# Moving three PSUM evacuations, one output store and three transposes to other steps of a scan loop

## The chip, the core and the metric

The program runs on one NeuronCore of a Trainium2 chip. The metric is the device time of one execution in microseconds, as the median of several executions. The engines work in parallel and meet at semaphores: PE (TensorE, matrix products), DVE (VectorE), ACT (ScalarE), POOL (GpSimd) and SP (SyncE, which here issues DMA transfers). Each engine runs its own instruction list strictly in the order in which it is written, so a wait holds up everything behind it on that engine.

## The reference, cut to what matters

The network has four layers on an input of 2 x 96 x 48 x 48, all in float32. The change touches only the selective scan of layer 0:

```python
phi = jnp.exp(-jnp.cumsum(dA, axis=3))
dbx = dlt[..., None] * jnp.swapaxes(b, 2, 3)[:, :, None] * xs[..., None]
h = phi * jnp.cumsum(dbx / (phi + 1e-12), axis=3)
y = jnp.einsum('bkdln,bknl->bkdl', h, c) + Ds[None, :, :, None]
```

There are 2 images x 192 channels = 384 rows (three tiles of 128 partitions), 4 scan directions `k`, 2304 positions and 16 states `n` for each row. `h` is computed as a linear recurrence along the positions, h = decay * h + input, once for each state, and `y` sums over the states. The directions are the image by rows, by rows backwards, by columns, and by columns backwards; the four results are added up.

## The kernel before

`l0_scan` (L586) does this. Its work is cut into U = 36 **units** `u`: 4 directions x 3 segments of 768 positions x 3 row tiles, in that order from outermost to innermost. A unit has N = 16 **steps** `n`, one for each state, so J = 576 steps `j = 16u + n` in all. Steps are named below by their `n` within the unit, as `b_r(8)`; the helper calls of a neighbouring step of another unit are said so. Every engine has a hand-written loop over the steps:

- **DVE** (L783 and after) runs `b_r(0)`, and then for each j first `b_r(j+1)` (L796, it multiplies a piece made by ACT with the product of v and B that PE left in two PSUM banks) and then the scan of j (L814). So the list is ... `b_r(7)`, scan(6), `b_r(8)`, scan(7), `b_r(9)` ... The semaphore `s_scan` counts finished scans.
- **ACT** loops over j with the decay for the scan lagging by LAG = 4: e = j - 4. In one iteration it waits until `s_scan` is e (that is, until the scan of step e-1 is finished), does the decay of e in the 256 columns of PSUM that two steps share (`shared_part`, L873), then the remaining 512 columns of step e+1 (`own_part`, L873), on even e a small copy `carry` (L895), and at the end `tanh(j)` (L882), which `b_r(j)` needs four steps later. In between lie the extra calls that this case is about.
- **PE** loops over j: `turn` at the three steps of TURN, then `v_b(j+1)` (L743, 24 small products that `b_r(j+1)` reads; it waits until `b_r(j)` is done, since the two banks are there once), and on even n `add_y` (L765) for a pair of steps, which sums the output in PSUM. `add_y` of a unit's first pair comes at n = 6. In units of directions 1 to 3 the `add_y` of the pairs from n = 10 on are followed by a product with the identity that adds the sum so far (L770).
- **POOL** multiplies h with C (`times_c`, L843), and makes images for `v_b` (L830). **SP** loads S, dlt, v and C.

Two chains of extra work run beside this:

1. *The transpose of v for the next unit.* It has three parts. `turn(u+1, part)` (PE, L754) writes a part to the one bank PV, and `empty(u+1, part)` (ACT, L889) copies it to SBUF. `turn` of part 1 waits until `empty` of part 0 has freed the bank, and that of part 2 waits for `empty` of part 1. The parts of PE's list are at n = 4, 7, 10 (TURN); those of ACT's list at n = 8, 11, 14 (EMPTY), because of LAG this is e = 4, 7, 10. In 35 of the 36 units there is such a next unit.
2. *The store of the finished unit's output.* `store(u-1)` (ACT, L866 in the directions 0 to 2, L869 in direction 3) copies 768 columns from PSUM at n = 9 of unit u (e = 5). `add_y` of the first pair of unit u waits for it (`s_evac`).

Both chains' ACT calls stand between the shared decay and the own decay of an iteration.

Of the kernel before, what the change touches and what calls it, by code (L numbers as in the profile page):

```python
# [585 lines left out]
def l0_scan(nc, a, ps, ident, Y, BC, na, d):  # L586
    with ExitStack() as ctx:
# [1 line left out]
        G = N // 2  # L589
        NR, NH, NHP, NG, NI = 6, 3, 3, 3, 11  # L590
        LATE, LAG = 5, 4
        TURN, EMPTY, STORE = (4, 7, 10), (LAG + 4, LAG + 7, LAG + 10), LAG + 5
        dlt, S = (sb(n, [128, 2, 2, SEG]) for n in ("dlt", "S"))
        v = sb("v", [128, SEG])
        vT = sb("vT", [128, 2, 6, 128])
# [20 lines left out]
        U = T * K * NSEG  # L616
# [3 lines left out]
        def place(u):  # L620
            ks, t = divmod(u, T)
            return t, ks // NSEG, ks % NSEG * SEG
# [26 lines left out]
        def so_far(u):  # L649

            t, k, c0 = place(u)
            return scan_order(Y[:, t, :], k)[:, c0 // W:(c0 + SEG) // W, :]
# [15 lines left out]
        def own_part(e):  # L668

            return slice(0, BANK) if e % 2 == 0 else slice(MID, SEG)  # L670

        def shared_part(e):

            return slice(BANK, SEG) if e % 2 == 0 else slice(0, MID)
# [6 lines left out]
        def column(j):  # L681

            u, n = divmod(j, N)
            t, k, _ = place(u)
            c = (t * K + k) * N + n
            return slice(c, c + 1)
# [4 lines left out]
        @block.sync  # L691
        def _(sp):
            def loads(u):
                t, k, c0 = place(u)
                i = u % 2
                if u:
                    sp.wait_ge(s_turn, 3 * u)
                vc = L - SEG - c0 if k % 2 else c0
                sp.dma_start(v[:, :], d["v"][t * K + k, :, vc:vc + SEG]).then_inc(s_v, 16)
                if u >= 2:  # L700
                    sp.wait_ge(s_scan, (u - 1) * N + 1)
                for tile, name in ((S, "S"), (dlt, "dlt")):
                    src = d[name][t * K + k].rearrange("(s p) c -> p s c", s=2)[:, :, c0:c0 + SEG]
                    for x in range(2):
                        sp.dma_start(tile[64 * x:64 * x + 64, i, :, :], src).then_inc(s_in[i], 16)

            sp.dma_start(places[:, :, :], a["places"]).then_inc(s_places, 16)
            loads(0)
            sp.dma_start(Ds[:, :, :], a["Ds"]).then_inc(s_ds, 16)
            for p in range(J // 2):  # L710
                u, g = divmod(p, G)
                t, k, c0 = place(u)
                if p >= NG:
                    sp.wait_ge(s_hc, p - NG + 1)
                for s in range(2 if t == 1 else 1):
                    for x in range(2):
                        sp.dma_start(cb[64 * x:64 * x + 64, p % NG, s, :],
                                     d["cf"][k, 2 * t + s, 2 * g + x, c0:c0 + SEG].unsqueeze(0).to_broadcast([64, SEG])
                                     ).then_inc(s_cb[p % NG], 16)
                if g == (0 if u == 0 else 1) and u + 1 < U:  # L720
                    loads(u + 1)
            for i in range(2):
                sp.wait_ge(s_in[i], 16 * NLOAD * U // 2)
            sp.wait_ge(s_v, 16 * U)
            for i in range(NG):
                sp.wait_ge(s_cb[i], c_loads(max(range(i, J // 2, NG))))
# [59 lines left out]
        def _(dve):  # L786
# [12 lines left out]
            for j in range(J):  # L799
                u, n = divmod(j, N)  # L800
                g, s = divmod(n, 2)
                t, _, c0 = place(u)
                if j + 1 < J:
                    b_r(j + 1)
                dve.wait_ge(s_own, j + 1)
                dve.wait_ge(s_shared, j + 1)
                dve.wait_ge(s_r, j + 1)
                if j // 2 >= NH:
                    dve.wait_ge(s_hc, j // 2 - NH + 1)
                    dve.wait_ge(s_last, j // 2 - NH + 1)  # L810
                if c0:
                    dve.wait_ge(s_last, (u - T) * G + g + 1)
                init = last[:, t, g, s:s + 1] if c0 else 0.0
                dve.tensor_tensor_scan(h[:, j // 2 % NH, s, :], da[j % 2], r[:, j % NR, :], init, ALU.mult, ALU.add  # L814
                                       ).then_inc(s_scan, 1)
# [39 lines left out]
        @block.scalar  # L855
        def _(act):
            act.wait_ge(s_init, 1)

            def store(u):
                t, k, _ = place(u)  # L860
                act.wait_ge(s_y, (u + 1) * G)
                if u:
                    act.wait_ge(s_evac, u)
                src = y_all.rearrange("p (r c) -> p r c", c=W)
                if k < K - 1:
                    act.activation(so_far(u), src, ACT.Copy).then_inc(s_evac, 1)  # L866
                else:
                    act.wait_ge(s_dsum, 1)
                    act.activation(so_far(u), src, ACT.Identity, scale=0.5, bias=dsum[:, t:t + 1]).then_inc(s_evac, 1)  # L869

            def decay(e, part, done):
                u, s = e // N, e % 2
                act.activation(da[e % 2][:, part], dlt[:, u % 2, s, part], ACT.Exp, scale=na[:, 0, column(e)]  # L873
                               ).then_inc(done, 1)

            def tanh(j):
                u, n = divmod(j, N)
                if n == 0:
                    act.wait_ge(s_in[u % 2], (u // 2 + 1) * (16 * NLOAD))
                if j >= NR:  # L880
                    act.wait_ge(s_scan, j - NR + 1)
                act.activation(r[:, j % NR, :], S[:, u % 2, n % 2, :], ACT.Tanh, bias=floor[:, :],  # L882
                               scale=na[:, 1, column(j)]).then_inc(s_tanh, 1)

            def empty(u, part):
                act.wait_ge(s_turn, 3 * u + part + 1)
                if u >= 2 and part == 0:
                    act.wait_ge(s_vb, (u - 1) * N)
                act.activation(vT[:, u % 2, 2 * part:2 * part + 2, :].rearrange("p c x -> p (c x)"), ps[:, PV:PV + 256],  # L889
                               ACT.Copy).then_inc(s_vt, 1)  # L890

            def carry(p):

                act.wait_ge(s_scan, 2 * p + 2)
                act.activation(last[:, place(p // G)[0], p % G, :], h[:, p % NH, :, SEG - 1], ACT.Copy  # L895
                               ).then_inc(s_last, 1)

            for part in range(3):
                empty(0, part)
            act.wait_ge(s_in[0], 16 * NLOAD)  # L900
            decay(0, own_part(0), s_own)
            for j in range(J + LAG):
                u, n = divmod(j, N)
                e = j - LAG
                if e >= 0:
                    if e:
                        act.wait_ge(s_scan, e)
                    decay(e, shared_part(e), s_shared)
                    if n == STORE and 0 < u < U:
                        store(u - 1)  # L910
                    if n in EMPTY and u + 1 < U:
                        empty(u + 1, EMPTY.index(n))
                    if e + 1 < J:
                        if (e + 1) % N == 0:
                            act.wait_ge(s_in[(e + 1) // N % 2], ((e + 1) // N // 2 + 1) * (16 * NLOAD))
                        decay(e + 1, own_part(e + 1), s_own)
                    if e and e % 2 == 0:
                        carry(e // 2 - 1)
                elif n in EMPTY and u + 1 < U:
                    empty(u + 1, EMPTY.index(n))  # L920
                if j < J:
                    tanh(j)
            carry(J // 2 - 1)
            store(U - 1)
            act.wait_ge(s_evac, U)
            act.wait_ge(s_last, J // 2)
# [1596 lines left out]
```

## Time and profile before

| what | us |
|---|---|
| median of 3 runs (2948.89 to 2967.28) | 2955.43 |
| the profiled execution | 2948.89 |
| its span, first to last instruction | 2947.0 |
| stage of the scan loop, first to last scan | about 346.8 to 1982 |
| DVE busy over the whole span | 2387.3 (81%) |
| PE busy over the whole span | 2192.8 (74%) |
| ACT busy over the whole span | 1630.6 (55%) |

"Busy" is the time in which an engine has an instruction in work. Matmuls are pipelined and their ends are modelled, so PE's share is rough. "Idle before" is what an engine waited ahead of an instruction, and the name behind the arrow is what it waited for. The granted clock is that of TensorE as a share of 2.4 GHz.

### The profile page before, as it was taken

The numbers are of one execution on the slowest core, as the hardware profiler recorded it, in microseconds if no ns is written. First come the engines' busy times: TensorE is split into PE (matmuls) and PEld (weight loads), VectorE is DVE, ScalarE is ACT, GpSimd is POOL, SyncE is SP. The second block draws the span as 40 slices with busy tenths as digits, with TensorE's granted clock in tenths as the row PEclk, the third lists the DMA queues.
The fourth block names the chain that finished last, engine by engine and source line by source line (L and its number), as shares of the span: only waits on it lengthen the run. The fifth ranks groups of instructions, "written<-read, shape, count | busy, mean of one in ns | idle before, by whom it ended". The sixth has DMA issues, their size and how long they took to land. (4 is left out here: it accounts for less than half of the span.)

```text
span 2947.0 us, 81072 instructions
## 1 busy us (share of the span) xinstructions
PE 2192.8 (74%) x35284; PEld 1281.5 (43%) x35284; DVE 2387.3 (81%) x1941; ACT 1630.6 (55%) x2709; POOL 1553.1 (53%) x653
## 2 busy tenths in 40 slices
PE   6765366676677767777777777778985999799579
PEld 3442244444444444444444444434442555355444
DVE  5659689899898989899989889986787777699720
ACT  1646478778777777777777777863230000363220
POOL 0225578779686868788787868764000000198000
PEclk9976599999898999999999999998997999899689
DMA  1166654636546455546364554525005453100360
GB/s 48 82 197 267 211 142 131 168 108 165 142 119 157 119 148 136 136 126 167 106 168 123 138 130 132 153 77 191 0 1 142 114 129 98 43 8 8 82 88 24
DMA packets 149634, 348.19 MB, mean 118 GB/s; under 512 B 47611, under 2 KB 56704, under 8 KB 144288
## 3 DMA queue, kind: packets, MB, share of 16 engines
q1 hardware_dynamic: 148192, 338.88, 42.4%
q8 instruction: 278, 4.55, 0.7%
q10 hardware_dynamic: 1088, 4.13, 0.6%
q14 instruction: 76, 0.62, 0.1%
HBM read 245.73 MB, written 57.29 MB: 103 GB/s over the span
## 5 line engine op out<-in xcount | busy, mean ns | idle before, releaser
L843 POOL TENSOR_TENSOR l0c_hc<-l0c_cb,l0c_h 128x1536 f32<-128x1536 f32 x288 | 996.3, 3459 | 383.7 <-DVE l0c_h L814 374.3
L743 PE MATMUL ps<-l0c_img,l0c_vT 64*64 64x64 f32 x27648 | 576.4, 229 | 460.9 <-DVE l0c_r L796 393.5
L873 ACT ACTIVATE ps<-l0c_dlt,l0b_na 128x512 f32<-128x512 f32 (+1 forms) x1152 | 637.6, 577 | 370.1 <-DVE l0c_h L814 366.2
L743 PEld LDWEIGHTS ps<-l0c_img,l0c_vT 64*64 64x64 f32 x27648 | 501.8, 141 | 634.9 <-issue 590.1
L814 DVE TENSOR_TENSOR_SCAN l0c_h<-ps,l0c_last,l0c_r 128x768 f32<-128x768 f32 x384 | 696.7, 1814 | 2.9 <-ACT ps L873 1.9
L796 DVE SCALAR_TENSOR_TENSOR l0c_r<-l0c_r,ps 128x768 f32<-128x768 f32 x576 | 540.7, 939 | 149.7 <-PE ps L743 141.2
L882 ACT ACTIVATE l0c_r<-l0c_S,l0c_floor,l0b_na 128x768 f32<-128x768 f32 x576 | 585.6, 1017 | 0.0
L765 PE MATMUL ps<-l0c_hc,l0c_places 128*64 128x256 f32 (+1 forms) x2304 | 494.7, 553 | 6.8 <-POOL l0c_hc L843 3.4
L814 DVE TENSOR_TENSOR_SCAN l0c_h<-ps,l0c_r 128x768 f32<-128x768 f32 x192 | 336.2, 1751 | 0.7 <-issue 0.4
L1549 PE MATMUL ps<-l_prod,l_wa 128*96 128x384 f32 (+1 forms) x888 | 291.9, 492 | 25.5 <-DVE l_prod L1466 25.5
L830 POOL TENSOR_TENSOR l0c_img<-l0b_BC,l0c_places 128x768 f32<-128x768 f32 x192 | 283.3, 1478 | 7.7 <-DMA l0c_places<-in_places 7.7
L765 PEld LDWEIGHTS ps<-l0c_hc,l0c_places 128*64 128x64 f32 x2304 | 153.3, 149 | 227.0 <-issue 200.2
L1549 PEld LDWEIGHTS ps<-l_prod,l_wa 128*96 128x96 f32 (+1 forms) x888 | 146.5, 165 | 170.4 <-issue 161.9
L173 POOL MEMSET l2g_pad<- 96x224 f32 (+1 forms) x8 | 1.8, 269 | 326.5 <-SPq L124 326.4
L1690 PE MATMUL ps<-l_rows,l_diag 128*128 128x384 f32 x468 | 159.5, 503 | 16.0 <-DMA l_rows<-l2g_pad 11.2
L1619 POOL TENSOR_TENSOR l_accp<-l_accp,l_prod 128x1152 f32<-128x1152 f32 x54 | 142.4, 2638 | 29.2 <-ACT l_prod L1638 21.8
L1466 DVE TENSOR_TENSOR l_prod<-l_turned,l_other 128x2304 f32<-128x2304 f32 (+1 forms) x48 | 122.6, 2558 | 40.6 <-PE ps L1549 38.1
L1670 DVE SCALAR_TENSOR_TENSOR ps<-l_rows,net_kern,ps 128x1152 f32<-128x1152 f32 x105 | 149.4, 1423 | 3.7
L1690 PEld LDWEIGHTS ps<-l_rows,l_diag 128*128 128x128 f32 x468 | 90.8, 195 | 84.2 <-issue 11.8
L430 PE MATMUL ps<-l0s_P,l0e_w_up 128*128 128x512 f32 (+1 forms) x144 | 75.4, 662 | 68.5 <-DVE l0s_dl L541 66.6
L1275 DVE SCALAR_TENSOR_TENSOR l0f_acc<-l0f_pad,l_c,l0f_acc 128x1152 f32<-128x1152 f32 x72 | 102.2, 1419 | 2.5
L754 PE MATMUL ps<-net_ident,l0c_v 128*64 128x128 f32 x864 | 77.7, 302 | 29.8 <-DMA l0c_v<-v 27.3
(272 smaller groups left out, 2157.8 us busy)
## 6 DMA issues: line engine op xcount, KB each, us to landing
l0c_cb<-cf SPq DMA_DIRECT2D x768, 192.0 KB, 3.9
l0c_S<-S SPq DMA_DIRECT2D x72, 384.0 KB, 5.6
l0c_dlt<-dlt SPq DMA_DIRECT2D x72, 384.0 KB, 7.8
l_other<-l_p SPq DMA_DIRECT2D x22, 864.0 KB, 6.0
dlt<-l0s_dl SPq DMA_DIRECT2D x36, 384.0 KB, 2.3
v<-l0s_vv SPq DMA_DIRECT2D x36, 384.0 KB, 2.3
S<-l0s_So SPq DMA_DIRECT2D x36, 384.0 KB, 3.0
l0c_v<-v SPq DMA_DIRECT2D x36, 384.0 KB, 4.6
```

The costliest lines, as they stand in the source:

```text
L743: mm = pe.matmul(ps[64 * x:64 * x + 64, o:o + 64], vT[rows, u % 2, c, 64 * s:64 * s + 64], img[rows, q % NI, x, c, :], start=True, stop=True)
L765: mm = pe.matmul(ps[64 * s:64 * s + 64, lo:hi], places[:, 0, :], hc[:, p % NHP, s, lo - PY:hi - PY], start=(g == 0), stop=(g == G - 1))
L796: dve.scalar_tensor_tensor(rj, rj, 1.0, blocks(j), ALU.add, ALU.mult).then_inc(s_r, 1)
L814: dve.tensor_tensor_scan(h[:, j // 2 % NH, s, :], da[j % 2], r[:, j % NR, :], init, ALU.mult, ALU.add).then_inc(s_scan, 1)
L830: pool.tensor_tensor(img[:, q % NI, :, :, :].rearrange("p n c t -> p (n c) t"), rows.to_broadcast([128, 12, 64]), places[:, k % 2, :].unsq ...
L843: pool.tensor_tensor(hc[:, p % NHP, :, :], rows, h[:, p % NH, :, :], ALU.mult).then_inc(s_hc, 1)
L873: act.activation(da[e % 2][:, part], dlt[:, u % 2, s, part], ACT.Exp, scale=na[:, 0, column(e)]).then_inc(done, 1)
L882: act.activation(r[:, j % NR, :], S[:, u % 2, n % 2, :], ACT.Tanh, bias=floor[:, :], scale=na[:, 1, column(j)]).then_inc(s_tanh, 1)
L1549: mm = pe.matmul(ps[0:C, o:o + CH], wa[0:height, i, :], prod[0:height, n % NPR, c * CH:(c + 1) * CH], start=(i == 0), stop=(i == PT - 1))
L1619: pool.tensor_tensor(accp[:, tl, :], accp[:, tl, :], prod[:, g % NPR, :], ALU.add).then_inc(s_ptap, 1)
L1670: ins = dve.scalar_tensor_tensor(sums, src, kern[:, tl, tap:tap + 1], sums, ALU.mult, ALU.add)
L1690: mm = pe.matmul(ps[:, o:o + CH], diag[:, tl, i, :], rows[:, tl, dy + 8 * c:dy + 8 * c + 8, dx:dx + W], start=(i == 0), stop=(i == NPE - 1))
```

## The change

The steps at which the extra calls are made are other ones, and in ACT's iteration these calls stand behind both decays and the carry, just before `tanh(j)`; the order of `store` and `empty` within an iteration plays no part, since they never fall on the same step. PE's `turn` parts go to n = 5, 7, 9, ACT's `empty` parts to n = 11, 13, 15 (e = 7, 9, 11), and the store to n = 10 (e = 6). Nothing is computed otherwise, and the numbers of instructions stay the same.

```diff
@@ -589,7 +589,7 @@
         G = N // 2
         NR, NH, NHP, NG, NI = 6, 3, 3, 3, 11
         LATE, LAG = 5, 4
-        TURN, EMPTY, STORE = (4, 7, 10), (LAG + 4, LAG + 7, LAG + 10), LAG + 5
+        TURN, EMPTY, STORE = (5, 7, 9), (11, 13, 15), LAG + 6
         dlt, S = (sb(n, [128, 2, 2, SEG]) for n in ("dlt", "S"))
         v = sb("v", [128, SEG])
         vT = sb("vT", [128, 2, 6, 128])
@@ -906,18 +906,16 @@
                     if e:
                         act.wait_ge(s_scan, e)
                     decay(e, shared_part(e), s_shared)
-                    if n == STORE and 0 < u < U:
-                        store(u - 1)
-                    if n in EMPTY and u + 1 < U:
-                        empty(u + 1, EMPTY.index(n))
                     if e + 1 < J:
                         if (e + 1) % N == 0:
                             act.wait_ge(s_in[(e + 1) // N % 2], ((e + 1) // N // 2 + 1) * (16 * NLOAD))
                         decay(e + 1, own_part(e + 1), s_own)
                     if e and e % 2 == 0:
                         carry(e // 2 - 1)
-                elif n in EMPTY and u + 1 < U:
+                if n in EMPTY and u + 1 < U:
                     empty(u + 1, EMPTY.index(n))
+                if n == STORE and 0 < u < U:
+                    store(u - 1)
                 if j < J:
                     tanh(j)
             carry(J // 2 - 1)
```

## Rows read from the trace of the kernel before

**Rows 1.** The page's costliest groups, DVE: count, busy, mean ns, idle before, releaser.

```profile
L814 DVE TENSOR_TENSOR_SCAN l0c_h<-ps,l0c_last,l0c_r 128x768 f32<-128x768 f32 x384 | 696.7, 1814 | 2.9 <-ACT ps L873 1.9
L796 DVE SCALAR_TENSOR_TENSOR l0c_r<-l0c_r,ps 128x768 f32<-128x768 f32 x576 | 540.7, 939 | 149.7 <-PE ps L743 141.2
```

**Rows 2.** Timeline of DVE, undisturbed: start us, duration us, instruction.

```profile
699.21 1.82 DVE L814 TENSOR_TENSOR_SCAN l0c_h<-ps,l0c_last,l0c_r 128x768 f32<-128x768 f32 x1
700.93 0.94 DVE L796 SCALAR_TENSOR_TENSOR l0c_r<-l0c_r,ps 128x768 f32<-128x768 f32 x1
701.78 1.82 DVE L814 TENSOR_TENSOR_SCAN l0c_h<-ps,l0c_last,l0c_r 128x768 f32<-128x768 f32 x1
```

**Rows 3.** Timeline of DVE, b_r(8) with idle time before: first, last of 26.

```profile
368.88 0.95 DVE L796 SCALAR_TENSOR_TENSOR l0c_r<-l0c_r,ps 128x768 f32<-128x768 f32 x1 [2.26 <-PE ps L743]
...
1956.61 0.95 DVE L796 SCALAR_TENSOR_TENSOR l0c_r<-l0c_r,ps 128x768 f32<-128x768 f32 x1 [0.26 <-PE ps L743]
```

**Rows 4.** The same for b_r(6): the first of 16.

```profile
410.36 0.95 DVE L796 SCALAR_TENSOR_TENSOR l0c_r<-l0c_r,ps 128x768 f32<-128x768 f32 x1 [5.14 <-PE ps L743]
```

**Rows 5.** The same for b_r(12): first, last of 27.

```profile
778.91 0.95 DVE L796 SCALAR_TENSOR_TENSOR l0c_r<-l0c_r,ps 128x768 f32<-128x768 f32 x1 [0.51 <-PE ps L743]
...
1968.01 0.95 DVE L796 SCALAR_TENSOR_TENSOR l0c_r<-l0c_r,ps 128x768 f32<-128x768 f32 x1 [1.00 <-PE ps L743]
```

**Rows 6.** The same for b_r(10): the first of two.

```profile
958.57 0.95 DVE L796 SCALAR_TENSOR_TENSOR l0c_r<-l0c_r,ps 128x768 f32<-128x768 f32 x1 [1.57 <-PE ps L743]
```

**Rows 7.** Timeline around 1169 us (unit 18), DVE's scan(3) and ACT's n = 8.

```profile
1167.31 1.75 DVE L814 TENSOR_TENSOR_SCAN l0c_h<-ps,l0c_r 128x768 f32<-128x768 f32 x1
...
1169.09 0.48 ACT L873 ACTIVATE ps<-l0c_dlt,l0b_na 128x256 f32<-128x256 f32 x1 [0.47 <-DVE l0c_h L814]
1169.51 0.37 ACT L889 ACTIVATE l0c_vT<-ps 128x256 f32<-128x256 f32 x1
```

**Rows 8.** Timeline of ACT in units 18 and 28: stores, both decays, carry, tanh.

```profile
1172.02 0.79 ACT L866 ACTIVATE l_Z<-ps 128x768 f32<-128x768 f32 x1
...
1176.66 1.09 ACT L873 ACTIVATE ps<-l0c_dlt,l0b_na 128x256 f32<-128x256 f32 x2 [2.33 <-DVE l0c_h L814]
1177.70 0.19 ACT L895 ACTIVATE l0c_last<-l0c_h 128x2 f32<-128x2 f32 x1
1177.79 1.01 ACT L882 ACTIVATE l0c_r<-l0c_S,l0c_floor,l0b_na 128x768 f32<-128x768 f32 x1
...
1628.07 1.55 ACT L869 ACTIVATE l_Z<-ps,l0c_dsum 128x768 f32<-128x768 f32 x1
```

**Rows 9.** Timeline of PE and DVE, unit 18: turn, v_b(11); v_b(12), b_r(12), v_b(13).

```profile
1185.95 0.66 PE L754 MATMUL ps<-net_ident,l0c_v 128*64 128x128 f32 x8
1187.61 0.93 PE L743 MATMUL ps<-l0c_img,l0c_vT 64*64 64x64 f32 x48 [1.00 <-DVE l0c_r L796]
...
1191.69 0.93 PE L743 MATMUL ps<-l0c_img,l0c_vT 64*64 64x64 f32 x48
1192.76 0.95 DVE L796 SCALAR_TENSOR_TENSOR l0c_r<-l0c_r,ps 128x768 f32<-128x768 f32 x1 [1.12 <-PE ps L743]
...
1193.86 0.93 PE L743 MATMUL ps<-l0c_img,l0c_vT 64*64 64x64 f32 x48 [1.24 <-DVE l0c_r L796]
```

**Rows 10.** Windows: length, busy of PE, PEld, DVE, ACT, POOL, granted clock, DMA, GB/s.

```profile
1170.00:1175.00 5.00, 1.24 (x48) 1.00 (x48) 2.56 (x3) 4.23 (x7) 2.58 (x1) 0.89 0.56 143
1175.00:1181.00 6.00, 5.89 (x103) 3.86 (x106) 4.25 (x3) 3.29 (x7) 3.45 (x1) 0.52 0.08 30
```

**Rows 11.** Timeline of PE and DVE at the low clock: v_b(7), b_r(7), turn; b_r(12).

```profile
1175.11 1.56 PE L743 MATMUL ps<-l0c_img,l0c_vT 64*64 64x64 f32 x48 [1.21 <-DVE l0c_r L796]
...
1176.80 0.95 DVE L796 SCALAR_TENSOR_TENSOR l0c_r<-l0c_r,ps 128x768 f32<-128x768 f32 x1 [0.16 <-PE ps L743]
...
1179.21 1.07 PE L754 MATMUL ps<-net_ident,l0c_v 128*64 128x128 f32 x8
...
1647.98 0.95 DVE L796 SCALAR_TENSOR_TENSOR l0c_r<-l0c_r,ps 128x768 f32<-128x768 f32 x1 [2.64 <-PE ps L743]
```

## What I expected, before the result was known

> **What bounds the kernel now.** I read the page's groups first: in the scan loop DVE scans 576 times and runs `b_r` 576 times, it almost never waits before a scan (2.9 us for the 384 of the larger form), and it waits 149.7 us in all before `b_r`, nearly always for PE's `v_b` [rows 1]. Then the timeline of DVE: undisturbed, one scan follows another after 701.78 - 699.21 = 2.57 us, with `b_r` between them, which starts 0.10 us before the scan's modelled end (699.21 + 1.82 = 701.03, against 700.93) [rows 2]. So DVE sets the pace: 576 x 2.57 = 1480 of the roughly 1635 us of this stage, and each microsecond that DVE waits is a microsecond of the program. I sorted the waits of DVE's timeline by step. Four steps hold most: `b_r(8)` 35.9 us in 26 units [rows 3], `b_r(6)` 36.0 us in 16 units [rows 4], `b_r(12)` 23.1 us in 27 units [rows 5], and `b_r(2)`, which nothing here touches. `b_r(10)` waited in two units only, 2.6 us in all [rows 6]. ACT and PE have slack on the average, so the question is not how much work they have but whether one of their calls is moved behind something that DVE waits for.
>
> **The change, part by part.** Nothing is added or removed; all the cost is in the order. I walk through each moved call with one question: what does its engine wait for ahead of it, and which `b_r` is behind it?
>
> *The empties and the turns.* Now `empty` of part 0 stands in ACT's n = 8, where ACT has waited for scan(3) only: scan(3) ends at 1167.31 + 1.75 = 1169.06, the shared decay starts at 1169.09, `empty` at 1169.51 [rows 7]. PE needs it for `turn` of part 1, ahead of `v_b(8)`, that is for `b_r(8)`, which DVE reaches after scan(6). That is three scans of slack. After the change this `empty` is in ACT's n = 11, which begins with the wait for scan(6), and comes after both decays. But `turn` of part 1 is still ahead of `v_b(8)` in PE's list, and `b_r(8)` is the very next instruction on DVE after scan(6). The slack is gone: all that lies between is now exposed. Behind that `turn` are queued `v_b(8)` and with it `b_r(8)`, scan(7) and all of DVE. The same at part 2: `empty` of part 1 is in ACT's n = 13, behind the wait for scan(8); `turn` of part 2 at n = 9 is ahead of `v_b(10)`, and `b_r(10)` follows scan(8) directly.
>
> The chain from the end of the scan: hand-over to ACT 0.03 [rows 7], both decays until the next ACT call 1177.70 - 1176.66 = 1.04 [rows 8], `empty` 0.37 [rows 7], hand-over to PE 0.15 (`b_r(12)` ends at 1193.71, `v_b(13)` starts at 1193.86) and `turn` 0.66 [rows 9], from the start of `v_b` to that of `b_r` 1192.76 - 1191.69 = 1.07 [rows 9]. Sum 3.32. Undisturbed, `b_r` would have begun 0.10 before the scan's end, so the wait is **3.42 us**. At `b_r(10)`: 35 units x 3.42 = 119.7 us.
>
> *The store.* It goes from ACT's n = 9 to n = 10, behind the wait for scan(5), and now delays ACT's n = 11. From the end of scan(5): 0.03 + 1.04, carry 0.19, store 0.79 (directions 0 and 1) or 1.55 (direction 3; I take it for 2 as well, which also writes by columns), `tanh` 1.01 [rows 8]. ACT begins n = 11 at +3.06 or +3.82, later than scan(6) ends (+2.57), and from there it is 3.29 to `b_r(8)`, which would have begun at 2.57 - 0.10 = +2.47. The wait is 3.88 or 4.64 us. Of the 35 units, unit 0 has no store (3.42), 18 have the short one and 16 the long: 3.4 + 18 x 3.88 + 16 x 4.64 = 147.5 us. PE's own wait for the store, at `add_y` of the first pair, ends at +2.05 or +2.81, and the `empty` that PE needs next ends only at 3.06 + 1.04 + 0.37 = +4.47 or +5.23, so this wait lies in the cover of that one. Were the cover gone, `v_b(8)`, undisturbed at 2.47 - 1.07 = +1.40, would be late by 0.65 or 1.41 us plus `add_y` in each unit.
>
> Together 267 us. Off go the waits now at these two steps, 35.9 + 2.6, which are for the same `v_b` and are over sooner, and some 10 us because I added ACT's durations though consecutive calls overlap by about 0.1. **Net 219 us** at the full clock.
>
> *The turn of part 0* goes from ahead of `v_b(5)` to ahead of `v_b(6)`. There it is no longer covered by PE's wait for `b_r`, but by what slack is left: nothing in an undisturbed unit, its own 0.66 [rows 9] in the 16 units where `b_r(6)` is late already [rows 4]: **+11 us**; the bounds are 0 and 35 x 1.07 = 37 at the low clock [rows 11].
>
> *The turn of part 2* leaves its place ahead of `v_b(11)`. One might hope for the 23.1 us of `b_r(12)` [rows 5]. But after that `turn` PE stood idle for 1.00 us, waiting for `b_r(10)`, before `v_b(11)` [rows 9]; what makes `v_b(12)` late is the `add_y` and the identity product behind `v_b(11)`. Gain 0.
>
> *The decay and carry ahead of the extra calls.* A scan waited for a decay for 1.9 us in 384 [rows 1]. Gain 0 to 2; I take 0.
>
> *TensorE's clock.* Where PE had been busy 1.24 of 5 us, the granted clock afterwards was 0.52, about the lower level of 1.2 GHz [rows 10]. After the change PE idles like this twice in each unit: before the first `add_y` and `turn` of part 1, and before `turn` of part 2. No row shows what the clock does then, so I bound it. Below: nothing. Above: both chains at the low clock, `turn` 1.07 for 0.66 and `v_b` to `b_r` 1.69 for 1.07 [rows 9, 11], 1.03 x 70 = 72 us, and `b_r(12)` waiting 2.64 instead of 1.00 [rows 5, 11] in 27 units, 44 us. I take half, **58 us**, since the low stretch after such a gap lasted about one chain here and not a unit. The Trainium skill (TensorE: Matmul & The Clock Gate, section "Wait — 56ns, not 53.3ns?") has matmuls at the low level take twice as long; the rows here show 1.56 / 0.93 = 1.7 and 1.07 / 0.66 = 1.6 for these small products [rows 9, 11]. By the page a chain would lose 0.66 + 0.93 = 1.59 us, 111 us over 70 chains as an estimate; I go by the rows.
>
> Sum: 219 + 11 + 58 = 288. Onto the profiled execution's own 2948.9 us (span 2947.0) this gives 3237; that execution is the fastest of three and 6.5 us under their median. **I predict 3237 us.**
>
> **The rivals.** *Only one of the two chains is exposed* (the hand-over at part 1 or 2 finds slack I don't see): 2949 + about 125 = 3074. Against it: the wait conditions are the same in form. *The empties are hidden and the order in ACT was the trouble* (the other side): if putting the decays first and `turn` of part 2 elsewhere frees `b_r(8)` and `b_r(12)`, 35.9 + 23.1 us go, and the time is 2890. It decides if the two chains cost less than 59 / 35 = 1.7 us a unit; I count 7.3 to 8.1. Scans that wait for no decay [rows 1] speak against it. *The change does nothing*: cost and gain both hidden, 2949 to 2960. *The clock stays low through the whole loop*: in the window at 0.52 PE was busy 5.89 of 6.00 us and DVE 4.25 [rows 10], 0.71 of the time; DVE's 1480 us would take 1480 / 0.71 = 2085 instead of 1635, and the time would be 2949 + 450 = 3399. For it: two gaps a unit. Against it: before, after as bad a gap, `b_r(12)` of the same unit waited 1.12 us as others do [rows 9], so the clock had come back.
>
> **How the numbers follow.** Forecast 0.78, one chain 0.07, clock low throughout 0.09, the other side 0.03, nothing 0.03. The forecast's own range: below, the waits at `b_r(6)` half vanish (18), each chain is 0.15 shorter and the clock costs nothing, 2949 + 219 - 28 = 3140; above, all bounds, 2949 + 219 + 72 + 44 + 37 = 3321. The other cases hold 0.22; I stretch the upper end a little, to 3330. About 1% is what a measurement of this kernel can tell from no change. Faster than that 0.03, within it 0.03, slower 0.94.
>
> **What would show it.** In the changed trace DVE waits about 4 us before `b_r(8)` and 3.4 or more before `b_r(10)` in each of 35 units; ACT's `empty` ends, and `turn`, `v_b` and `b_r` follow at once; the waits at `b_r(12)` stay at 0.3 to 1.0, or 2.6 where the clock is low; the mean granted clock in the loop falls. Wrong would be: `b_r(10)` as quiet as now, or waits spread over all steps with the clock near 0.5.

## The result, and the profile of the changed kernel

The changed kernel takes 3277.18 us as the median of 4 runs (3268.25 to 3283.98), the kernel before 2952.16 as the median of 4 (2934.64 to 2967.28). The ratio is 1.1101, with a 95% interval of 1.1033 to 1.1172: 11% slower. The profiled execution took 3271.3 us, 322.4 more than the one of before.

The page's line for `b_r`, to be held against [rows 1], is this:

```profile
L796 DVE SCALAR_TENSOR_TENSOR l0c_r<-l0c_r,ps 128x768 f32<-128x768 f32 x576 | 541.0, 939 | 458.2 <-PE ps L743 444.9
```

DVE works as long as before (541.0 us in `b_r` for 540.7). Its wait ahead of `b_r` grew from 149.7 to 458.2 us, by 308.5, and that is nearly the whole loss. The releaser is still PE's `v_b`. I summed the waits of DVE's timeline by the step of the `b_r` that they stand before, over all 36 units (waits under 0.15 us, 2 and 4 us in all, are left out):

| before | kernel before, us | changed, us | difference |
|---|---|---|---|
| b_r(8) | 35.9 | 163.0 | +127.1 |
| b_r(10) | 2.6 | 135.2 | +132.6 |
| b_r(12) | 23.1 | 73.2 | +50.1 |
| b_r(6) | 36.0 | 45.5 | +9.5 |
| all other steps | 50.4 | 37.0 | -13.4 |

Here are the waits of one unit (22) in DVE's timeline, to be held against [rows 3], [rows 5] and [rows 6]:

```profile
1557.60 0.95 DVE L796 SCALAR_TENSOR_TENSOR l0c_r<-l0c_r,ps 128x768 f32<-128x768 f32 x1 [5.41 <-PE ps L743]
...
1561.05 1.81 DVE L814 TENSOR_TENSOR_SCAN l0c_h<-ps,l0c_last,l0c_r 128x768 f32<-128x768 f32 x1
1567.08 0.95 DVE L796 SCALAR_TENSOR_TENSOR l0c_r<-l0c_r,ps 128x768 f32<-128x768 f32 x1 [4.23 <-PE ps L743]
...
1575.43 0.95 DVE L796 SCALAR_TENSOR_TENSOR l0c_r<-l0c_r,ps 128x768 f32<-128x768 f32 x1 [2.88 <-PE ps L743]
```

The three waits stand before `b_r(8)`, `b_r(10)` and `b_r(12)`. The middle one can be followed link by link in the timeline of all engines:

```profile
1562.89 1.09 ACT L873 ACTIVATE ps<-l0c_dlt,l0b_na 128x256 f32<-128x256 f32 x2 [0.44 <-DVE l0c_h L814]
...
1563.92 0.36 ACT L889 ACTIVATE l0c_vT<-ps 128x256 f32<-128x256 f32 x1
...
1564.33 1.12 PE L754 MATMUL ps<-net_ident,l0c_v 128*64 128x128 f32 x8 [3.26 <-ACT l0c_vT L889]
...
1565.38 1.56 PE L743 MATMUL ps<-l0c_img,l0c_vT 64*64 64x64 f32 x48
```

scan(8) ends at 1561.05 + 1.81 = 1562.86. ACT begins 0.03 later, `empty` follows 1.03 after that and takes 0.36, `turn` starts 0.05 after its end, `v_b(10)` 1.05 later, and `b_r(10)` 1.70 later still: 4.22 in all. PE had stood still for 3.26 us, waiting for `empty`. In all 35 units `turn` of part 2 starts 0.05 us after the end of this `empty`.

Before `b_r(8)` of the same unit it is another wait that ends last. PE and ACT:

```profile
1552.29 2.83 PE L765 MATMUL ps<-l0c_hc,l0c_places 128*64 128x512 f32 x8 [3.32 <-ACT l_Z L866]
...
1553.94 0.37 ACT L889 ACTIVATE l0c_vT<-ps 128x256 f32<-128x256 f32 x1
...
1554.90 1.07 PE L754 MATMUL ps<-net_ident,l0c_v 128*64 128x128 f32 x8
```

PE waits 3.32 us for the store and then runs `add_y`, which takes 2.83 us. `empty` of part 0 has ended at 1554.31 when `turn` starts at 1554.90, with no wait of its own: it follows `add_y`. So it is in 29 of the 35 units, where `turn` starts 0.12 to 0.60 us after the end of `empty`; in the other six it starts 0.05 after it and waits for it.

The same unit in windows, with the columns of [rows 10]; the first is the gap before the first `add_y`, the second `add_y`, `turn` and `v_b(8)`, then the gap before `turn` of part 2, the chain with what follows it, and the work after:

```profile
1549.50:1552.20 2.70, 0.00 (x0) 0.00 (x0) 2.69 (x3) 2.55 (x5) 1.75 (x1) 0.69 1.05 266
1552.30:1557.50 5.20, 5.17 (x64) 3.06 (x64) 0.00 (x0) 2.93 (x5) 3.03 (x2) 0.51 0.79 198
1561.10:1564.30 3.20, 0.00 (x0) 0.00 (x0) 1.76 (x2) 2.76 (x7) 3.20 (x2) 0.98 0.00 0
1564.40:1573.90 9.50, 8.26 (x114) 4.70 (x114) 5.36 (x4) 4.24 (x9) 4.89 (x3) 0.50 0.28 85
1574.40:1580.00 5.60, 4.36 (x155) 3.14 (x154) 4.57 (x4) 2.35 (x5) 2.13 (x2) 1.00 0.51 143
```

Both stretches before a late `b_r` ran at a granted clock of 0.50 to 0.51, that is at 1.2 GHz, each after one in which PE did nothing at all. The second low stretch goes on for 9.5 us: over `v_b(11)`, `add_y` and into the identity product ahead of `v_b(12)`. The mean clock of the execution fell from 0.908 to 0.848.

### The profile page after: what moved, and what is told of

The parts are those of the page before. It is cut to its first block and busy times, and to the rows that moved or that the text cites. A ratio compares the mean times of both kernels' runs of the same rounds, so it can differ in the third digit from the quotient of the medians.

```text
span 3269.4 us, 81072 instructions
## 1 busy us (share of the span) xinstructions
PE 2328.4 (71%) x35284; PEld 1365.6 (42%) x35284; DVE 2394.7 (73%) x1941; ACT 1624.9 (50%) x2709; POOL 1550.8 (47%) x653
## 3 DMA queue, kind: packets, MB, share of 16 engines
q1 hardware_dynamic: 148192, 338.88, 38.1%
q8 instruction: 278, 4.55, 0.6%
## 5 line engine op out<-in xcount | busy, mean ns | idle before, releaser
L873 ACT ACTIVATE ps<-l0c_dlt,l0b_na 128x512 f32<-128x512 f32 (+1 forms) x1152 | 626.1, 575 | 692.6 <-DVE l0c_h L814 690.3
L743 PE MATMUL ps<-l0c_img,l0c_vT 64*64 64x64 f32 x27648 | 625.0, 243 | 465.2 <-DVE l0c_r L796 404.2
L796 DVE SCALAR_TENSOR_TENSOR l0c_r<-l0c_r,ps 128x768 f32<-128x768 f32 x576 | 541.0, 939 | 458.2 <-PE ps L743 444.9
L743 PEld LDWEIGHTS ps<-l0c_img,l0c_vT 64*64 64x64 f32 x27648 | 545.6, 153 | 623.0 <-issue 587.5
L765 PE MATMUL ps<-l0c_hc,l0c_places 128*64 128x256 f32 (+1 forms) x2304 | 551.8, 609 | 86.8 <-ACT l_Z L866 58.7
L765 PEld LDWEIGHTS ps<-l0c_hc,l0c_places 128*64 128x64 f32 x2304 | 165.9, 162 | 339.3 <-issue 225.8
L754 PE MATMUL ps<-net_ident,l0c_v 128*64 128x128 f32 x864 | 95.8, 359 | 133.1 <-ACT l0c_vT L889 108.0
L1617 POOL TENSOR_TENSOR l_accp<-l_accp,l_prod 128x1152 f32<-128x1152 f32 x54 | 142.3, 2636 | 29.1 <-ACT l_prod L1636 21.8
L1464 DVE TENSOR_TENSOR l_prod<-l_turned,l_other 128x2304 f32<-128x2304 f32 (+1 forms) x48 | 122.6, 2558 | 40.6 <-PE ps L1547 38.1
L754 PEld LDWEIGHTS ps<-net_ident,l0c_v 128*64 128x64 f32 x864 | 72.4, 185 | 175.2 <-ACT l0c_vT L889 137.8
L1688 PEld LDWEIGHTS ps<-l_rows,l_diag 128*128 128x128 f32 x468 | 90.9, 195 | 83.9 <-DMA l_rows<-l2g_pad 11.3
```

The lines of the kernel that those rows point to most:

```text
L743: mm = pe.matmul(ps[64 * x:64 * x + 64, o:o + 64], vT[rows, u % 2, c, 64 * s:64 * s + 64], img[rows, q % NI, x, c, :], start=True, stop=True)
L754: mm = pe.matmul(ps[64 * x:64 * x + 64, PV + 128 * c:PV + 128 * c + 128], halves(v[:, :])[:, x, 2 * part + c, :], ident[:, :], start=True, ...
L765: mm = pe.matmul(ps[64 * s:64 * s + 64, lo:hi], places[:, 0, :], hc[:, p % NHP, s, lo - PY:hi - PY], start=(g == 0), stop=(g == G - 1))
L796: dve.scalar_tensor_tensor(rj, rj, 1.0, blocks(j), ALU.add, ALU.mult).then_inc(s_r, 1)
L1688: mm = pe.matmul(ps[:, o:o + CH], diag[:, tl, i, :], rows[:, tl, dy + 8 * c:dy + 8 * c + 8, dx:dx + W], start=(i == 0), stop=(i == NPE - 1))
```

## The experiments

The theory: two waits without slack (`empty` of part 0 for `b_r(8)`, of part 1 for `b_r(10)`), a store that is late for `b_r(8)`, and a low clock in the gaps that these leave. The rivals are the new order inside ACT's iteration, only one of the causes, and a clock that is low for another reason. All results in one table; the columns by step are sums of DVE's waits in us, "all" is the page's figure for L796 (or its shifted line), "clock" the mean granted clock of the profiled execution.

| kernel | median us | ratio to before, 95% interval | b_r(6) | b_r(8) | b_r(10) | b_r(12) | all | clock |
|---|---|---|---|---|---|---|---|---|
| before | 2955.2 | 1 | 36.0 | 35.9 | 2.6 | 23.1 | 149.7 | 0.908 |
| changed | 3277.2 | 1.1101, 1.1033 to 1.1172 | 45.5 | 163.0 | 135.2 | 73.2 | 458.2 | 0.848 |
| e1 order alone | 2949.5 | 0.9984, 0.9955 to 1.0013 | 42.0 | 36.6 | 4.2 | 22.8 | 151.6 | 0.908 |
| e2 store alone | 3028.8 | 1.0246, 1.0214 to 1.0279 | 37.9 | 123.9 | 1.6 | 21.8 | 233.1 | 0.896 |
| e3 store back | 3254.3 | 1.1001, 1.0963 to 1.1039 | 40.5 | 134.8 | 135.0 | 72.9 | 433.7 | 0.846 |
| e4 turns later | 3078.2 | 1.0397, 1.0352 to 1.0442 | 47.4 | 131.5 | 13.2 | 38.1 | 282.6 | 0.883 |
| e5 busy gaps | 3228.6 | 1.0925, 1.0891 to 1.0958 | 61.5 | 191.5 | 109.5 | 24.3 | 428.9 | 0.890 |
| e6 chain at 10 | 3152.8 | 1.0681, 1.0644 to 1.0719 | 32.6 | 47.9 | 129.0 | 85.7 | 339.8 | 0.873 |
| e7 turns later, store back | 2965.2 | 1.0036, 1.0015 to 1.0058 | 39.2 | 27.1 | 5.7 | 42.1 | 162.4 | 0.908 |
| e8 spread | 2913.6 | 0.9868, 0.9837 to 0.9899 | 40.1 | 29.8 | 0.8 | 0 | 116.3 | 0.905 |
| e9 busy gap at 10 | 3214.9 | 1.0884, 1.0826 to 1.0942 | 38.2 | 153.8 | 121.5 | 26.3 | 404.4 | 0.888 |
| e10 loads later | 2928.2 | 0.9894, 0.9864 to 0.9924 | 0.2 | 3.1 | 11.3 | 32.9 | 133.9 | 0.908 |

The median of the kernel before moved between 2952 and 2957 us from one set of runs to the next; each ratio is against the runs of its own time.

### e1: the order alone

```diff
 (against the changed kernel)
-        TURN, EMPTY, STORE = (5, 7, 9), (11, 13, 15), LAG + 6
+        TURN, EMPTY, STORE = (4, 7, 10), (LAG + 4, LAG + 7, LAG + 10), LAG + 5
```

> The kernel before, with only the order inside ACT's iteration changed: empty and store stand behind both decays and the carry; TURN, EMPTY and STORE keep their old steps (4, 7, 10), (8, 11, 14), 9. Theory (the added waits come from the steps chosen, not from this order): the empties and the store end some 0.6 us later in an iteration that has two or three scans of slack, so the ratio to the kernel before is 1.00 (0.995 to 1.01), and DVE's wait before b_r(8) stays near 36 us in all, before b_r(10) near 3. Rival (the order is a good part of the loss): more than 30 us slower. Rival (putting the decays first helps): more than 15 us faster.

The ratio is 0.9984 with 1 inside its interval, and the waits at the four steps stay as before. At the old steps, where the calls stand inside ACT's iteration neither costs nor brings anything; the loss comes with the step numbers. Where no slack is left the order does count, since the own decay then stands ahead of `empty`: `empty` starts 1.03 us after ACT's first decay of the iteration where it started 0.42 after it [rows 7]. Over the 35 waits before `b_r(10)` that is some 21 us, an estimate; no run has the new steps with the old order.

### e2: the store alone

```diff
 (against the kernel before)
-        TURN, EMPTY, STORE = (4, 7, 10), (LAG + 4, LAG + 7, LAG + 10), LAG + 5
+        TURN, EMPTY, STORE = (4, 7, 10), (LAG + 4, LAG + 7, LAG + 10), LAG + 6
```

> The kernel before, with the store alone one iteration later (n = 10, still between the two decays); turns and empties as before. Theory: the store ends at +1.24 us (directions 0 and 1) or +2.0 us (2 and 3) after scan(5), PE's first add_y then takes 1.44, turn of part 1 0.66, v_b 1.07, so b_r(8) waits about 2.0 us (18 units) or 2.7 us (17 units), 82 us in all for 36 before: +45 us at the full clock, up to +80 with a low clock now and then; 2995 to 3035. Rival (the store has three steps of slack and costs nothing alone, all the loss is from the empties): 2950 to 2965.

It is 2.5% slower, in the expected range, so the store alone counts. But `b_r(8)` waited 123.9 us for an expected 82. One unit of its timeline shows what my sum left out:

```profile
1352.94 2.83 PE L765 MATMUL ps<-l0c_hc,l0c_places 128*64 128x512 f32 x8 [1.34 <-ACT l_Z L866]
...
1355.56 1.06 PE L754 MATMUL ps<-net_ident,l0c_v 128*64 128x128 f32 x8
```

PE waits for the store (L866) and then runs `add_y` and `turn` at the low clock (`turn` takes 1.06 where [rows 9] has 0.66): from the start of `add_y` to that of `turn` it takes 2.62 us, where I had 1.44.

### e3: the store back at its step

```diff
 (against the changed kernel)
-        TURN, EMPTY, STORE = (5, 7, 9), (11, 13, 15), LAG + 6
+        TURN, EMPTY, STORE = (5, 7, 9), (11, 13, 15), LAG + 5
```

> The changed kernel with the store back at n = 9. Theory: both empty-turn chains stay, so b_r(10) waits about 135 us in all as in the changed kernel; at b_r(8) ACT is no longer late, each wait falls from 4.5 to about 3.4 to 4.2 us, 163 us to 120 to 147: 15 to 40 us faster than the changed kernel, 3235 to 3262. Rival (the store is the main cause of the wait before b_r(8)): b_r(8) falls under 60 us in all and the time under 3180.

3254.3 us, 23 less than the changed kernel, in the expected range; `b_r(8)` falls by 28 us, and `b_r(10)` and `b_r(12)` don't move. The store alone adds 88 us of wait before `b_r(8)` to the kernel before, but only 28 to a kernel that has the chain: the two overlap. Here, with the store back, it is the chain that ends last: `turn` waits for `empty` in 34 of the 35 units. In the changed kernel it is the store with the slow `add_y` in 29 of them.

### e4: the turns later, so that the empties have slack

```diff
 (against the changed kernel)
-        TURN, EMPTY, STORE = (5, 7, 9), (11, 13, 15), LAG + 6
+        TURN, EMPTY, STORE = (5, 9, 11), (11, 13, 15), LAG + 6
```

> The changed kernel with TURN = (5, 9, 11): the turns of parts 1 and 2 stand two steps later on PE, so that each empty that they wait for has two scans of slack again; empties and store stay as changed. Theory: b_r(10) and b_r(12) lose the chain, and with the gap the low clock goes too; what is left before b_r(8) is PE's wait for the late store: store end +2.05 or +2.81, add_y 1.44, v_b 1.07, against +2.47: 2.1 or 2.9 us, some 85 us in all. b_r(10) near 5, b_r(12) back to 25 to 35 us: 3277 - 78 - 130 - 43 = about 3025 (2995 to 3060). Rival (the empties' place behind the decays, or the low clock by itself, holds DVE up): 3150 or more.

It gives back 199 us. `b_r(10)` falls from 135.2 to 13.2 and `b_r(12)` from 73.2 to 38.1 with the empties where the change put them, so it is the distance between an empty and its turn that counts. The time is 18 us above my range, and again by `b_r(8)`: 131.5 us where 85 were expected, the low-clock `add_y` of e2. The four kernels with the new empties give `b_r(8)` all cases: 27.1 us with neither the chain nor the late store (e7), 134.8 with the chain alone (e3), 131.5 with the late store alone (here), 163.0 with both.

### e7: the same with the store back

```diff
 (against the changed kernel)
-        TURN, EMPTY, STORE = (5, 7, 9), (11, 13, 15), LAG + 6
+        TURN, EMPTY, STORE = (5, 9, 11), (11, 13, 15), LAG + 5
```

> The changed kernel with TURN = (5, 9, 11) and the store back at n = 9: both chains and the late store taken away, the empties stay at n = 11, 13, 15. Theory: only small things are left, turn of part 2 ahead of v_b(12) (b_r(12) at 38 us as with the turns later, for 23 before) and turn of part 0 at n = 5: 2955 to 2985. Rival (the store is not the cause of what is left before b_r(8) with the turns later): above 3050.

2965.2 us, 0.36% above the kernel before, and the clock is back at 0.908. With the chains and the late store away, nothing of the loss is left but 19 us at `b_r(12)`, where `turn` of part 2 now stands in the way: the same 27 units wait as in the kernel before, most of them 0.58 to 0.60 us longer, about one `turn`. That the other steps give back some of it makes the ratio so small.

### e6: one chain alone

```diff
 (against the changed kernel)
-        TURN, EMPTY, STORE = (5, 7, 9), (11, 13, 15), LAG + 6
+        TURN, EMPTY, STORE = (4, 7, 9), (LAG + 4, 13, 15), LAG + 5
```

> One chain alone: TURN = (4, 7, 9), EMPTY = (8, 13, 15), STORE = 9, in the changed order inside ACT's iteration (which cost nothing by itself). Only the empty of part 1 lacks slack for the turn of part 2. Theory: b_r(10) waits 3.1 to 4.2 us in each of 35 units, about 130 us in all, and b_r(12) rises to about 70, since it lies in the low clock that this gap leaves; b_r(8) stays near 36: 2955 + 130 + 48 = 3133 (3110 to 3150). Rival (b_r(12) is late because both gaps together pull the clock down): b_r(12) stays near 30, 3085 or so.

One chain costs 6.8%, some 196 us: 126 at `b_r(10)` itself and 63 at `b_r(12)`, which has no late empty of its own. So the rise at `b_r(12)` hangs on the gap just before `turn` of part 2 and on no other. My range ended at 3150; it came out 3 us above.

### e5 and e9: PE kept busy in the gaps

```diff
 (against the changed kernel; zero is a tile of zeros, so the products add nothing)
+            def fill(count):
+                for _ in range(count):
+                    pe.matmul(ps[:, PY:PY + 128], zero[:, :], ident[:, :], start=False, stop=False)
...
+                if n in (7, 9) and u + 1 < U:
+                    fill(3 if n == 7 else 12)
                 if n in TURN and u + 1 < U:
                     turn(u + 1, TURN.index(n))
```

In e9 only `fill(12)` at n = 9 is left.

> The changed kernel with added products of a zero tile (they add zero to the output sum) on PE, 3 ahead of turn of part 1 and 12 ahead of turn of part 2, where PE is idle anyway. All the waits of the semaphores stay. Theory (the clock falls in the gap and the rest of the surplus is this): the chain before b_r(10) runs at full clock in all units, 3.13 us each, 135 to about 110 us in all, and b_r(12) falls from 73 to about 25 to 35 us; b_r(8) keeps most of its gap (before add_y no product can be added) and falls little, 163 to 150: 60 to 90 us faster than the changed kernel, 3190 to 3215, mean granted clock up from 0.85 to about 0.88. Rival (b_r(12) waits longer because its products are really later for another reason): b_r(12) stays near 73 and the time within 15 us of the changed kernel, or worse by the added products.

> As with the busy gaps, but the 12 added products stand ahead of turn of part 2 alone; the 3 ahead of turn of part 1 are gone. With both, b_r(10) and b_r(12) fell to 110 and 24 us, but b_r(8) rose from 163 to 192. Theory (the 3 products stood behind the late add_y at a low clock, in the way of the turn): b_r(8) is back at about 163 to 170, b_r(10) and b_r(12) stay at 110 and 24: 20 to 30 us faster than with both, about 3203, 75 us faster than the changed kernel. Rival (the fill at n = 9 shifts the low clock of the next unit's first gap, and makes b_r(8) wait longer): b_r(8) stays near 190, about 3228.

Adding work to PE made the kernel faster, by 49 us (e5) and 62 us (e9). In e5 that is 11 short of the expected range of 60 to 90, in e9 13 short of the expected 75. In e5 `b_r(10)` waits 3.13 us in every one of the 35 units (109.5 in all) and `b_r(12)` is back at 24.3. The chain of one unit in e9, PE's timeline:

```profile
1568.23 2.94 PE L775 MATMUL ps<-net_ident,l0c_zero 128*128 128x128 f32 x24
1571.57 0.66 PE L755 MATMUL ps<-net_ident,l0c_v 128*64 128x128 f32 x8 [0.39 <-ACT l0c_vT L898]
1572.15 0.93 PE L744 MATMUL ps<-l0c_img,l0c_vT 64*64 64x64 f32 x48
```

and DVE's:

```profile
1573.22 0.95 DVE L805 SCALAR_TENSOR_TENSOR l0c_r<-l0c_r,ps 128x768 f32<-128x768 f32 x1 [3.13 <-PE ps L744]
...
1579.47 0.95 DVE L805 SCALAR_TENSOR_TENSOR l0c_r<-l0c_r,ps 128x768 f32<-128x768 f32 x1 [0.80 <-PE ps L744]
```

`turn` still waits for `empty`, so the chain is the same; but `turn` and `v_b` take 0.66 and 0.93 us instead of 1.12 and 1.56, at a granted clock of 1.00 (from 1571.5 to 1573.1 us), and `b_r(12)` waits 0.80 instead of 2.88. Nothing but PE's activity in the gap differs, so the surplus over the chain at full clock is the clock. What I got wrong is `b_r(8)` in e5: it rose to 191.5, since three products stood behind the late `add_y`, ahead of `turn`. With these gone it is 153.8 (e9), 9 under the changed kernel, where 163 to 170 were expected. In e9 `b_r(10)` is at 121.5 and not at 110: nine units wait 3.8 to 5.3 us. In these PE's timeline has the added products running right up to `turn`, which so waits for them and no longer for `empty`. One of them:

```profile
739.60 3.07 PE L775 MATMUL ps<-net_ident,l0c_zero 128*128 128x128 f32 x22
742.60 0.66 PE L755 MATMUL ps<-net_ident,l0c_v 128*64 128x128 f32 x8
```

What made them late is the low clock once more: in these nine units the `add_y` ahead of the added products took 2.2 to 2.8 us where the others took 1.5, and the granted clock over the 3 us before the end of scan(8) was 0.50 to 0.72, where it was 1.00 in the other 26. In each of the nine the clock had been low without a break since the gap before `b_r(8)`, which e9 leaves as it is.

### e8: a faster kernel

The waits of before at `b_r(12)`, `b_r(8)` and `b_r(2)` had a cause of their own, which the change does not touch: on PE an even n has `v_b`, `add_y` and extra work, an odd n has `v_b` alone. This kernel starts from the one before and spreads the extra work:

```diff
-        TURN, EMPTY, STORE = (4, 7, 10), (LAG + 4, LAG + 7, LAG + 10), LAG + 5
+        TURN, EMPTY, STORE = (4, 8, 10), (LAG + 4, LAG + 8, LAG + 10), LAG + 5
...
-            return [(PY, at, rows[:, 0:full, :]),
+            half = full // 2
+            return [(PY, PY + half * W, rows[:, 0:half, :]),
+                    (PY + half * W, at, rows[:, half:full, :]),
...
-                if place(u)[1] and 2 <= g < 2 + len(y_pieces(u)):
-                    lo, hi, src = y_pieces(u)[g - 2]
+
+            def add_so_far(p):
+                u, g = divmod(p, G)
+                if place(u)[1] and 1 <= g < 1 + len(y_pieces(u)):
+                    lo, hi, src = y_pieces(u)[g - 1]
...
                 if j >= LATE and (j - LATE) % 2:
                     add_y((j - LATE) // 2)
+                elif j > LATE:
+                    add_so_far((j - LATE) // 2 - 1)
```

> A try for a faster kernel, from the kernel before: turn of part 1 goes from n = 7 to n = 8, where PE waits for b_r anyway, its empty of part 1 from n = 11 to 12; the identity products that add the sum so far go from the even n, behind add_y, to the odd n, which have no add_y, and the one of 480 columns is cut into two of 240. Theory (in the kernel before b_r(8) waits for the turn behind add_y, b_r(12) and b_r(2) for the product behind add_y): b_r(12) falls from 23 to under 5 us, b_r(8) from 36 to 15 to 25, b_r(2) from 17 to under 12: 30 to 50 us faster, 2905 to 2930, ratio 0.983 to 0.990. Rival (those waits come from late instructions or a low clock and only move to the next step): within 10 us of the kernel before.

2913.6 us, ratio 0.9868 with an interval of 0.9837 to 0.9899: faster than both kernels, 1.3% under the one before. `b_r(12)` waits no more (23.1 before) and `b_r(2)` 3.8 us for 16.8. `b_r(8)` fell only from 35.9 to 29.8, less than expected. The run moves one `turn` as well as spreading the products, so the 1.3% belongs to both; by the steps most of it is the products'.

### e10: the loads later

```diff
 (against e8: the loads of S and dlt in a function of their own, loads_s)
                 if g == (0 if u == 0 else 1) and u + 1 < U:
                     loads(u + 1)
+                if g == 4 and u + 1 < U:
+                    loads_s(u + 1)
```

> The spread kernel with the loads of S and dlt for the next unit (1.5 MB in four transfers) issued at the fifth pair of a unit instead of the second; the load of v stays. What is still open is the wait before b_r(6), 36 to 47 us in every kernel so far, in which PE stops in the midst of the 48 products of a v_b, where no semaphore stands. Theory (these stops come with the burst of the loads): the waits at steps 5, 6 and 7 (66 us) fall by more than half and come back at steps 11 to 14. Rival (they hang on the place in the program and not on the loads): they stay at 6. The time stays within 15 us of the spread kernel in the first case and in the second.

The waits at steps 5, 6 and 7 fell from 65.9 us to 0.6, and steps 9 to 14 rose from 3.3 to 115.8 (I had expected 11 to 14; 93.7 of it is there). They moved with the loads, so they come with them. One such stop in e10, on PE, in the middle of a `v_b`; `b_r(9)` then waited 3.34 us:

```profile
1040.53 0.76 PE L752 MATMUL ps<-l0c_img,l0c_vT 64*64 64x64 f32 x34 [1.06 <-DVE l0c_r L810]
...
1044.62 0.70 PE L752 MATMUL ps<-l0c_img,l0c_vT 64*64 64x64 f32 x14 [3.33 <-issue]
```

and the windows of this stop and of a quiet stretch 23 us before:

```profile
1040.00:1044.60 4.60, 0.76 (x34) 0.66 (x34) 2.11 (x2) 4.01 (x8) 2.93 (x2) 0.86 1.05 231
1017.00:1021.00 4.00, 2.18 (x100) 1.87 (x100) 4.00 (x4) 3.56 (x6) 4.00 (x2) 1.00 0.21 53
```

34 of the 48 products are done, then PE issues nothing for 3.33 us while all DMA engines are busy (share 1.05, against 0.21), though no semaphore stands between these products. The profile shows more of what goes on there. PE's stops of over 1 us that no semaphore explains all end 2.3 to 3.0 us after the start of a 16 KB transfer on the queue that the profile calls "q8 instruction": 29 of 29 in e10, 28 of 28 in e8, 27 of 27 in the kernel before. The loop has 245 such transfers, and a moment picked at random stands so far behind one in some 10 cases of 100. In e10 the DMA engines' share over the 3 us ahead of the transfer was 1.02 on average where a stop followed, 0.42 where none did. The one shown starts at 1042.00, 2.62 us before PE goes on.

At the later steps the waits cost DVE more, 133.9 us in all against 116.3. The median is 15 us above that of e8, but the two ratios' intervals overlap, so whether e10 is the slower one is open.

## Why the prediction was right, and where it missed

**The span with no slack was read rightly.** At `b_r(10)` the wait shows up where the prediction put it and with its links, in each of the 35 units. From the scan's end the chain at the full clock is 3.13 us (e5) where the links of the prediction add up to 3.32; the 0.10 by which `b_r` would have begun sooner is lost as well, but is no idle time of DVE. The hand-over to `turn` was 0.05 and not 0.15, and `v_b` follows `turn` after 0.58 and not 0.66. The two decays do stand in the chain, 1.03 for 1.04. e4 and e7 take the chains away by moving the turns alone, and the loss of the chains goes with them.

**The cover over the late store is the step that failed.** The prediction let PE's wait for the store lie "in the cover of" the wait for `empty`, and its clock term counts `turn` and `v_b` at the low level but not the `add_y` between store and `turn`. That `add_y` took 2.83 us in 32 of the 35 units, where it takes 1.51 at the full clock; so in 29 units `turn` came after it and not after `empty`, and the path by the store set `b_r(8)`. The two paths end close together, which is why the sum came out all the same. The store was to make 34 waits longer by delaying ACT's n = 11, by 0.46 or 1.22 us, 27.8 in all, and taking it back gives 28.2 (e3). But ACT's delay was 0 to 0.84 us and 9.1 in all; 12.8 us are `turn` starting after `empty` had ended, and 4.6 are unit 35, which has the store and no chain and stands in no term of the prediction: 26.5 of the 28.2. That 27.8 and 28.2 agree is luck. The same low clock in `add_y` is what my expectations for e2 and e4 lacked.

**Turn of part 2 and b_r(12), the gain of 0.** Right: with that `turn` at n = 9 and PE kept busy, `b_r(12)` waits 24.3 us (e5) and 26.3 (e9) for 23.1 in the kernel before.

**Turn of part 0.** Predicted +11 at `b_r(6)`, seen +9.5. This one I can't call shown: the same sum is 42.0 in e1, with that turn at n = 4, and 39.2 in e7, with it at n = 5. In e10 it is 0.2, so most of what stands there comes with the loads.

**The order inside ACT's iteration.** Predicted 0, measured 0.9984 at the old steps (e1). In the chain the prediction counted both decays, which is right, and is the part that the order has in the loss.

**The clock is the term that was mis-sized.** I took half of a bound of 116 us, 58, "since the low stretch after such a gap lasted about one chain here and not a unit". It did not: it lasted 9.5 us in the unit shown, over the chain and on to the product ahead of `v_b(12)`. By steps, with the half in it, the prediction gave about +125 at `b_r(8)` (147.5 less 35.9 and half of the overlap of 10, and 18 for the clock) and +130 at `b_r(10)` (119.7 less 2.6 and the other half, and 18), against +127.1 and +132.6 measured; at `b_r(8)` by another path than the predicted one. At `b_r(12)` it gave +22, and +50.1 was measured, more even than the bound of 44: the wait reached 2.89 us and not 2.64, and units of direction 0, which have no identity product and waited for nothing there, waited up to 1.58. Keeping PE busy in the gaps brought `b_r(10)` from 135.2 to 109.5 and `b_r(12)` from 73.2 to 24.3 (e5): 75 us of the clock at these two steps alone. The profiled execution (3271.3) exceeds the predicted 3237 by 34 us: 28 at `b_r(12)`, 5 at `b_r(8)` and `b_r(10)`, -2 at `b_r(6)`, -13 at the other steps, and 16 outside these waits: 9 of them outside the loop, and the other 7 about what the 0.10 us of lost overlap comes to at some 70 waits. At `b_r(10)` two errors met: the chain was summed too long (3.32 for 3.13) and the clock too cheap (18 for 26 us, since 26 of the 35 units were at the low level for a part of the chain or all of it).

The page of the Trainium skill that I had weighed (TensorE: Matmul & The Clock Gate, section "Wait — 56ns, not 53.3ns?") would have added 1.59 us to a chain at the low clock, an estimate. The rows give 4.22 - 3.13 = 1.09, close to my 1.03: for these small products the low level takes 1.7 times as long and not twice (1.12 for 0.66, 1.56 for 0.93), and here the measurement decides. `add_y` with its longer products takes 2.83 for 1.51, 1.9 times.

**The rivals.** Only one chain exposed: there are two, and e6 shows that even one costs 196 us and not the 125 that I had put on it, as the clock at `b_r(12)` comes with it. The clock low throughout: no, it is back at 1.00 within each unit. The other side, that the order in ACT was the trouble of the kernel before: e1, which changes that order alone, is not faster. That the change does nothing: no, by 11%.

## What to carry to other kernels

When a call is moved that frees a buffer for another engine, count the distance in iterations between what its engine waits for there and the first instruction behind the other engine's wait. Here three scans of slack cost nothing, and two next to nothing (e7). One scan, the late store of e2, cost 88 us of wait, and none cost a whole chain of five links each time, though no engine had a single instruction more. Add to such a chain the low clock of TensorE, for every product on the way and not only for those of the chain itself, and let it run on past the chain. When two late waits lead to the same instruction, look in the trace for the one that ends last: here the sum was right with the wrong one. And look at what shares a step with what: spreading PE's extra work more evenly over even and odd steps, with one `turn` moved, brought 1.3%, where moving waits about had brought nothing.

## What the runs showed of the hardware that I had not expected

Filling a gap of PE with useless products made the program faster by 62 us (e9), with a mean granted clock of 0.888 for 0.848. PE had done nothing for 2.7 and 3.2 us before the low stretches shown.

PE can stop in the midst of a run of matmuls for 1 to 5 us with no semaphore in the way, mostly when a burst of loads keeps all DMA engines busy; the stops moved with the loads (e10). The kernel before has 53 us of waits at these steps (5 to 7); there the loads were not moved. The Trainium skill says that each engine fetches its instructions by a DMA queue of its own, and that the cost of this is mostly hidden (Runtime: NRT & Kernel Launch, section "Instruction fetch mechanics"). The trace shows such a queue, with 4.55 MB in the program before, or 64 bytes for each of PE's 70568 instructions if it is PE's, and there is a transfer on it 2.3 to 3.0 us before the end of each stop of over 1 us (e10, e8 and the kernel before). So the cost is not hidden in these places, and late instructions are the likely cause. Not shown is what holds them up: the transfer itself takes 1.26 us there and 1.13 to 1.14 elsewhere, and when it was asked for stands in no record.
